# Splitting a group's normalisation over two steps of a fused attention and expert kernel, and moving three other pieces of work beside it

## The chip, the cores and the metric

The kernel runs on one core of a Trainium2 chip. The metric is the device time of one execution in microseconds (us), and the figure compared is the median of several runs.

## The reference

A gated cross-attention block is followed by a mixture of experts with top-1 routing. `x` is 8 batches of 512 tokens by 512, `ctx_768` 8 batches of 512 tokens by 384, all in float32.

```python
q = (layernorm(x) @ Wq + bq)          # 16 heads of 32
k = (ctx @ Wk + bk); v = (ctx @ Wv + bv)
attn = softmax(clip(q @ k.T * scale, -CLAMP, CLAMP))
x = x + tanh(g_xattn) * ((attn @ v) @ Wo + bo)
...
h = gelu(buf[e] @ w1[e] + b1[e]); eo = h @ w2[e] + b2[e]     # 8 experts, capacity 768
x = x + tanh(g_ffn) * y
```

## The kernel before

The program has two halves. The first, `attention`, computes the attention of all batches, the output projection, the second layer norm and the router's logits. The second, `experts`, computes the eight experts. The change touches the first half alone.

**Steps.** Work is laid out by hand in steps. A step s stands for one tile of scores: one head and 128 queries against all 512 keys. A group is four heads of one batch, 16 steps; a batch has four groups, 64 steps; eight batches make 512 steps, and a tail follows. Below, place p of a batch means step 64 b + p. Each engine runs the same loop over s and puts its share of a step into its own queue, in the order of the code; the engines meet only through semaphores. An engine works strictly down its queue, so one waiting instruction holds up all behind it.

**What one step holds.** TensorE (PE): `score(s)`, one matmul into one of two score banks (line L553), which waits until VectorE has read the tile two steps back; `turned_score(s - 22)`, the same scores of an earlier group with keys on the partitions (L564); in every fourth step, at places 2, 6, 10 and so on, `weigh`, the products of the probabilities with the values and with ones into `att_bank` and `sum_bank` (L578, L581); then the fills of the step. VectorE (DVE): `row_max(s)`, the row maximum of the score tile (L772), then whatever else the step lists. ScalarE (ACT): the exponentials of `turned_score`, and the high part of each fill. GpSimd (POOL): a clip of the probabilities and the two small operations of a reciprocal square root. SyncE issues the DMAs, also in the order of the code.

**Fills.** A table `PLAN` gives for each batch at which places TensorE computes the operands that the following groups need: kind x (transposes of the normalised x of the next batch), c (transposes of its context, L476), q, k and v (projections, L486 and L499, in two or three parts on different steps). Every fill gets one of two PSUM banks, alternating in the order in which the fills end (`proj_bank0`, `proj_bank1`). For x, c, q and k ScalarE first writes the rounded high part, and VectorE then the remainder (`low`); a fill may begin only when the `low` of the fill before it in the same bank is done. VectorE does the `low` of a fill one step after the step of the fill, behind that step's `row_max`. Kind m is a small transposition of the row maxima of a finished group, at places 1, 17, 33 and 49.

**Queries and keys.** After its `low`, a q or k tile goes to DRAM in two DMAs of 256 KB (`parts_q`, `parts_k`, L323 and L325) and comes back restacked in three (L336) for the tiles `qs` and `ks`; the first `score` of a group waits for all of them.

**Normalisation.** When a group's last `weigh` is done, VectorE turns the sums (`sumT`), takes the reciprocal (`rinv`), turns that back (`rinvT`) and multiplies `att_bank` by it into `att`. This happens at places 11, 27, 43 and 59. The first `weigh` of the next group, at places 14, 30, 46 and 62, waits for `att_done`, since it overwrites `att_bank`.

**Layer norm of the next batch.** VectorE takes the statistics of `xn` at places 9 to 12 and sums them at 14, GpSimd takes the power at 16, and VectorE finishes at 28 and normalises at 29 to 32.

Of the kernel before, what the change touches and what calls it, by code (L numbers as in the profile page):

```python
# [80 lines left out]
def attention(nc, keep, early, Wo, x, ctx_in, Wq, bq, Wk, bk, Wv, attn_dram, rows_dram):  # L81
# [10 lines left out]
    B, S, C = x.shape  # L92
    CK = ctx_in.shape[2]
    T = S // P
# [5 lines left out]
    GT = HG * T  # L100
    GROUPS = B * CT
    TILES = GROUPS * GT
    BT = CT * GT
    SLOTS, QUADS = 3, 3
    STACK = 3 * 16
    TURN, WEIGH, NORM = 22, 5, 1
# [6 lines left out]
    PLAN = [((0, 1, 3), "q", 1, 0), ((4, 5, 7), "k", 1, 0), ((11, 13), "v", 1, 0)]  # L113
    PLAN += [((16, 17, 19), "q", 2, 0), ((20, 21, 23), "k", 2, 0), ((24, 25, 27), "q", 3, 0), ((28, 29, 31), "k", 3, 0)]
    PLAN += [((32, 33), "v", 2, 0), ((35, 36), "v", 3, 0)]
    PLAN += [((s,), "x", c, 1) for c, s in enumerate((37, 39, 40, 41))] + [((s,), "c", c, 1) for c, s in enumerate((43, 44, 45))]
    PLAN += [((47, 48, 49), "q", 0, 1), ((51, 52, 53), "k", 0, 1), ((60, 61), "v", 0, 1)]
    HEAD = [("x", c) for c in range(CT)] + [("c", c) for c in range(CKT)] + [("q", 0), ("k", 0), ("v", 0)]
    BASE = (B - 1) * BT
    ROUTE = [BASE + r for r in (86, 102, 114)] + [BASE + 16 * b + 78 for b in range(3, B)]  # L120
# [23 lines left out]
    for i, (s, kind, n, b) in enumerate(FILLS):  # L144
        if kind in ("q", "k"):
            g = b * CT + n
# [18 lines left out]
    with ExitStack() as ctx:  # L165
# [26 lines left out]
        v = sb("v", [P, T, C])  # L192
# [125 lines left out]
        def _(sp):  # L318
# [63 lines left out]
            for s in range(-1, LAST):  # L382
                for i in at_step.get(s, []):
                    _, kind, n, b = FILLS[i]
                    if kind == "x" and n == CT - 1 and b + 1 < B:
                        sp.wait_ge(fill_full, i + 1)
                        sp.dma_start(xn[:], xr[b + 1]).then_inc(x_in, 16)
                    if kind == "c" and n == CKT - 1 and b + 1 < B:
                        sp.wait_ge(fill_full, i + 1)
                        sp.dma_start(cx[:], cr[b + 1]).then_inc(ctx_in_s, 16)  # L390
                    if kind == "m":
                        lay_shift(n)
                for i in write_at.get(s, []):
                    write_parts(i)
                for i in read_at.get(s, []):
                    stack(i)
                u = s - TURN - WEIGH - NORM - 1
                if 0 <= u < TILES and u % GT == GT - 1:
                    g = u // GT
                    sp.wait_ge(att_done, g + 1)  # L400
                    sp.dma_start(attn_dram[g], att[g % 2][:]).then_inc(att_out[g % 2], 16)
                for u in range(B):
                    if s == BASE + 16 * u + 32:
                        load_att(u)
                    if s == BASE + ((33, 52, 72)[u] if u < 3 else 16 * u + 39):
                        load_residual(u)
                    if s == BASE + 16 * u + 64:
                        store_x1(u)
# [5 lines left out]
        @block.gpsimd  # L414
        def _(pool):
            def deviation(b):
                pool.wait_ge(aggr_done, (b + 1) * T)
                pool_rsqrt(pool, keep, rsqrt_done, b * 2, mv[:, :, 1], r0[:])

            def clip(n):  # L420
                pool.wait_ge(exp_done, (n + 1) * HG)
                pool.tensor_scalar(prob[n % QUADS][:], prob[n % QUADS][:], 1.0, EXP_FLOOR, ALU.min, ALU.max).then_inc(clipped, 1)  # L422

            def add_bias(b, t):
                pool.wait_ge(res_in[b % 4], 16 * (b // 4 + 1))
                pool.wait_ge(bias_set, 1)
                pool.tensor_tensor(res[b % 4][:, t, :], res[b % 4][:, t, :], bo_b[:], ALU.add).then_inc(biased, 1)

            def row_deviation(b):
                pool.wait_ge(paggr_done, (b + 1) * T)  # L430
                pool.wait_ge(pnewton, 4 * b)
                pool_rsqrt(pool, keep, prsqrt_done, 2 * b, pmv[:, :, 1], pr0[:])

            pool.memset(padrow[:], 0.0).then_inc(pad_made, 1)
            pool.memset(rwT[:], 0.0).then_inc(rwT_cleared, 1)
            pool.wait_ge(pad_made, 1)
            pool.wait_ge(rwT_cleared, 1)
            pool.dma_start(rows_dram[N:N + 1, :], padrow[:]).then_inc(pad_out, 16)
            for i in range(SLOTS):
                pool.memset(f32(ks[i][R3:R3 + 1, :, :]), -1.0).then_inc(minus_made, 1)  # L440
            pool.wait_ge(minus_made, SLOTS)
            pool.wait_ge(keep["made"], MADE)
            deviation(0)
            for s in range(LAST):
                if s % BT == 16 and s // BT + 1 < B:
                    deviation(s // BT + 1)
                u = s - TURN
                if 0 <= u < TILES and u % HG == HG - 1:
                    clip(u // HG)
                for b in range(B):  # L450
                    if 0 <= s - BASE - 16 * b - 46 < T:
                        add_bias(b, s - BASE - 16 * b - 46)
                    if s == BASE + 16 * b + 65:
                        row_deviation(b)
            pool.wait_ge(pad_out, 16)
# [241 lines left out]
        def _(dve):  # L697
            def layernorm_stats(b, t):
                if t == 0:
                    dve.wait_ge(x_in, (b + 1) * 16)  # L700
                dve.bn_stats(stats[:, t, :], xn[:, t, :]).then_inc(stats_done, 1)
# [69 lines left out]
                dve.wait_ge(score_full, s + 1)  # L771
                dve.tensor_reduce(top[g % 2][:, n:n + 1], score_bank[s % 2][:], AX_X, ALU.max).then_inc(top_done, 1)  # L772

            def normalise(g):
                dve.wait_ge(weighed, (g + 1) * T)
                dve.transpose(sumT[:], sum_bank[:]).then_inc(norm, 1)
                dve.wait_ge(norm, 3 * g + 1)
                dve.reciprocal(rinv[:], sumT[:].rearrange("p (q d) -> p q d", d=D)[:, :, 0]).then_inc(norm, 1)
                dve.wait_ge(norm, 3 * g + 2)
                dve.transpose(rinvT[:], rinv[:].unsqueeze(2).to_broadcast([P, S // D, D])).then_inc(norm, 1)  # L780
                dve.wait_ge(norm, 3 * g + 3)
                if g >= 2:
                    dve.wait_ge(att_out[g % 2], 16 * (g // 2))
                dve.tensor_tensor(att[g % 2][:], att_bank[:], rinvT[:], ALU.mult).then_inc(att_done, 1)
# [62 lines left out]
            for s in range(-1, LAST):  # L847
                if 0 <= s < TILES:
                    row_max(s)
                u = s - TURN - WEIGH - NORM  # L850
                if 0 <= u < TILES and u % GT == GT - 1:
                    normalise(u // GT)
                for i in at_step.get(s if s < 0 else s - 1, []) if s else []:
                    if FILLS[i][1:] == ("q", 0, 0):
                        weights_low(2)
# [4 lines left out]
                    if FILLS[i][1:3] == ("k", CT - 1):  # L860
                        b = FILLS[i][3]
# [3 lines left out]
                            dve.tensor_reduce(nan_row[:], nan_acc[:], AX_X, ALU.add).then_inc(nan_s, 1)  # L865
                b, q = s // BT + 1, s % BT
                if 0 <= s and b < B:
                    if q in range(9, 9 + T):
                        layernorm_stats(b, q - 9)
                    if q == 14:  # L870
                        layernorm_sums(b)
                    if q == 28:
                        layernorm_deviation(b)
                    if q in range(29, 29 + T):
                        layernorm(b, q - 29)
# [667 lines left out]
```

## Time and profile before

| what | us |
|---|---|
| median of 3 runs | 1988.55 (1986.46 to 1990.6) |
| profiled execution, its own time | 1984.08 |
| its span, first to last instruction | 1982.4 |
| PE busy in the span | 1804.4 (91%) |
| DVE busy in the span | 1183.0 (60%) |
| ACT busy in the span | 752.9 (38%) |
| mean granted TensorE clock | 0.964 of full |

The profiled execution is one run; the median is that of three others. A busy PE is not PE at its peak, since matmuls are pipelined. The granted clock is the share of 2.4 GHz that TensorE was given; it takes two levels, 1.2 GHz (0.5) and 2.4 GHz (1.0).

### The profile page before, as it was taken

The page shows a single profiled execution, that of the slowest core. Times are in us where ns is not written, and L with a number is a line of the kernel's source. Part 1 is how long each engine was busy: PE and PEld are TensorE (multiplying, and loading weights), DVE is VectorE, ACT ScalarE, POOL GpSimd, SP SyncE. Part 2 cuts the span into 40 slices and gives each one's busy share as a digit, 9 for nine tenths or more (in the row PEclk, how much of TensorE's full clock was granted, in tenths as well). Part 3 has the DMA queues.
Part 4 walks back from the last instruction along what each step waited for, and adds up shares of the span by engine and source line. Part 5 has one row for each costly group of instructions (what it writes and reads, how often), then busy time and mean ns, then how long its engine had stood idle before and what let it go on. Part 6 is the DMA issues. An engine that isn't in the chain of part 4 may idle for free. (4 is left out here: it accounts for less than half of the span.)

```text
span 1982.4 us, 27313 instructions
## 1 busy us (share of the span) xinstructions
PE 1804.4 (91%) x10317; PEld 1355.5 (68%) x10317; DVE 1183.0 (60%) x2040; ACT 752.9 (38%) x1425; POOL 469.8 (24%) x320
## 2 busy tenths in 40 slices
PE   3899999999999999998874999999999999997997
PEld 2555555555555556555654988889888888886996
DVE  3667666666767675778865645554554536465521
ACT  2244544444544444533331423433333325252320
POOL 1132233323232322244321203030131203121001
PEclk9899999999999999999996999999999999999999
DMA  6444545454545434623334634232232414242200
GB/s 207 128 134 134 139 128 144 113 150 115 144 108 154 119 100 112 177 95 134 135 126 124 223 112 141 91 108 100 87 123 86 144 59 142 91 130 94 86 22 32
DMA packets 127997, 237.49 MB, mean 120 GB/s; under 512 B 16711, under 2 KB 21447, under 8 KB 127824
## 3 DMA queue, kind: packets, MB, share of 16 engines
q1 hardware_dynamic: 120144, 214.36, 35.6%
q0 software_dynamic: 7712, 21.09, 3.3%
q8 instruction: 108, 1.77, 0.4%
q14 instruction: 33, 0.27, 0.0%
HBM read 176.35 MB, written 71.63 MB: 125 GB/s over the span
## 5 line engine op out<-in xcount | busy, mean ns | idle before, releaser
L772 DVE TENSOR_REDUCE top<-score_bank 128x1 f32<-128x512 f32 x512 | 348.3, 688 | 268.5 <-PE score_bank L553 268.2
L681 ACT ACTIVATE prob<-turn_bank 128x512 f32<-128x512 f32 x512 | 301.4, 597 | 399.0 <-PE turn_bank L564 398.2
L422 POOL TENSOR_SCALAR prob<-prob 128x2048 f32<-128x2048 f32 x128 | 243.1, 1900 | 567.0 <-ACT prob L681 567.0
L1280 ACT ACTIVATE gel<-up_bank,b1s 128x384 f32<-128x384 f32 x256 | 149.1, 582 | 480.7 <-PE up_bank L1157 459.0
L553 PE MATMUL score_bank<-ks,qs 96*128 96x512 f32 x512 | 231.5, 454 | 37.7 <-DVE top L772 21.3
L1379 DVE CAST hh<-gel 128x768 fp32r<-128x768 f32 x128 | 72.1, 563 | 298.1 <-ACT gel L1280 297.2
L1157 PE MATMUL up_bank<-gTh,w1l 128*128 128x256 f32 (+1 forms) x1024 | 187.5, 306 | 38.0 <-issue 25.8
L553 PEld LDWEIGHTS score_bank<-ks,qs 96*128 96x128 f32 x512 | 98.1, 192 | 172.3 <-issue 103.0
L564 PE MATMUL turn_bank<-qs,ks 97*128 97x512 f32 x512 | 206.9, 404 | 1.0 <-DMA qs<-shift_dram 0.9
L1157 PEld LDWEIGHTS up_bank<-gTh,w1l 128*128 128x128 f32 x1024 | 158.5, 194 | 43.5 <-issue 28.0
L1094 POOL DMA_INDIRECT out<-res,idx_s x48 | 47.5, 990 | 592.5 <-DVE res L1365 587.4
L1157 PE MATMUL up_bank<-gTl,w1h 128*128 128x256 f32 (+1 forms) x1024 | 184.5, 303 | 0.0
L1157 PE MATMUL up_bank<-gTh,w1h 128*128 128x256 f32 (+1 forms) x1024 | 183.2, 301 | 0.0
L1174 PE MATMUL ey_bank<-w2h,hl 128*128 128x512 f32 x576 | 159.9, 399 | 0.0
L1174 PE MATMUL ey_bank<-w2l,hh 128*128 128x512 f32 x576 | 157.6, 395 | 0.0
L1174 PE MATMUL ey_bank<-w2h,hh 128*128 128x512 f32 x576 | 157.6, 395 | 0.0
L1157 PEld LDWEIGHTS up_bank<-gTl,w1h 128*128 128x128 f32 x1024 | 156.5, 193 | 0.0
L1157 PEld LDWEIGHTS up_bank<-gTh,w1h 128*128 128x128 f32 x1024 | 155.7, 192 | 0.0
L578 PE MATMUL att_bank<-prob,v 128*32 128x512 f32 x1024 | 141.9, 627 | 0.0
L581 PE MATMUL sum_bank<-prob,ones 128*32 128x512 f32 x1024 | 135.9, 603 | 0.0
L1088 POOL DMA_INDIRECT xg<-rows_dram,idx_g x42 | 94.8, 2257 | 171.0 <-DVE res L1358 160.3
L1174 PEld LDWEIGHTS ey_bank<-w2h,hh 128*128 128x128 f32 x576 | 107.9, 187 | 26.5
(233 smaller groups left out, 2543.7 us busy)
## 6 DMA issues: line engine op xcount, KB each, us to landing
w1s<-in_L_ffn_w SPq DMA_DIRECT2D x32, 1024.0 KB, 5.0
w2s<-in_L_ffn_w SPq DMA_DIRECT2D x32, 1024.0 KB, 5.2
qs<-parts_q SPq DMA_DIRECT2D x96, 256.0 KB, 4.0
ks<-parts_k SPq DMA_DIRECT2D x96, 256.0 KB, 4.9
xn<-in_x SPq DMA_DIRECT2D x8, 1024.0 KB, 6.6
parts_q<-qh SPq DMA_DIRECT2D x32, 256.0 KB, 2.1
parts_q<-ql SPq DMA_DIRECT2D x32, 256.0 KB, 2.4
parts_k<-kh SPq DMA_DIRECT2D x32, 256.0 KB, 2.6
```

The lines of the kernel that those rows point to most:

```text
L422: pool.tensor_scalar(prob[n % QUADS][:], prob[n % QUADS][:], 1.0, EXP_FLOOR, ALU.min, ALU.max).then_inc(clipped, 1)
L553: pe.matmul(score_bank[s % 2][:], qs[g % SLOTS][0:R3, j, t * P:(t + 1) * P], ks[g % SLOTS][0:R3, j, :], start=True, stop=True).then_inc(sc ...
L564: pe.matmul(turn_bank[u % 2][:], ks[g % SLOTS][0:R3 + 1, j, k * P:(k + 1) * P], qs[g % SLOTS][0:R3 + 1, j, :], start=True, stop=True).then ...
L578: pe.matmul(att_bank[j * D:(j + 1) * D, :], v[:, k, h * D:(h + 1) * D], prob[n % QUADS][:, j, :], start=(k == 0), stop=(k == T - 1))
L581: last = pe.matmul(sum_bank[j * D:(j + 1) * D, :], ones[:, 0:D], prob[n % QUADS][:, j, :], start=(k == 0), stop=(k == T - 1))
L681: act.activation(prob[n % QUADS][:, j, :], turn_bank[u % 2][:], ACT.Exp).then_inc(exp_done, 1)
L772: dve.tensor_reduce(top[g % 2][:, n:n + 1], score_bank[s % 2][:], AX_X, ALU.max).then_inc(top_done, 1)
L1088: pool.indirect_dma_start(xg[:, k, :], None, rows_dram, bass.IndirectOffsetOnAxis(ap=idx_g[:, k:k + 1], axis=0), bounds_check=N, oob_is_er ...
L1157: last = pe.matmul(up_bank[n % 2][:, 0:width], w[:, k, f * P:(f + 1) * P], t[:, k, half * HALF:half * HALF + width], start=(i == 0 and k = ...
L1174: last = pe.matmul(y_bank[k][:], h[:, f, k * P:(k + 1) * P], w[:, f, :], start=(c == 0 and i == 0 and f == 0), stop=(c == CH - 1 and i == ...
L1280: act.activation(gel[f % 2][:, half * HALF:(half + 1) * HALF], up_bank[n % 2][:, 0:HALF], ACT.Gelu, bias=b1s[:, c * FT + f:c * FT + f + 1] ...
L1379: dve.tensor_copy(hh[s][:, f, :], gel[f % 2][:]).then_inc(hh_done, 1)
```

## The change

The normalisation of a group becomes two functions. `turn_sums` keeps the first two of its four operations (`sumT`, `rinv`) and stays at its place. `normalise` keeps the other two (`rinvT`, `att`) and moves to the next step, behind that step's `row_max`. SyncE stores `att` one step later. The context transposes of the next batch move from places 43, 44, 45 to 44, 45, 47, and the first query and key projections of the next batch from (47, 48, 49) and (51, 52, 53) to (48, 49, 51) and (52, 53, 55). The statistics move from places 9 to 12 to 14 to 17, their sums from 14 to 18, GpSimd's power from 16 to 20. The number and size of all operations stay the same.

```diff
@@ PLAN
-    PLAN += [((s,), "x", c, 1) for c, s in enumerate((37, 39, 40, 41))] + [((s,), "c", c, 1) for c, s in enumerate((43, 44, 45))]
-    PLAN += [((47, 48, 49), "q", 0, 1), ((51, 52, 53), "k", 0, 1), ((60, 61), "v", 0, 1)]
+    PLAN += [((s,), "x", c, 1) for c, s in enumerate((37, 39, 40, 41))] + [((s,), "c", c, 1) for c, s in enumerate((44, 45, 47))]
+    PLAN += [((48, 49, 51), "q", 0, 1), ((52, 53, 55), "k", 0, 1), ((60, 61), "v", 0, 1)]
@@ SyncE
-                u = s - TURN - WEIGH - NORM - 1
+                u = s - TURN - WEIGH - NORM - 2
@@ GpSimd
-                if s % BT == 16 and s // BT + 1 < B:
+                if s % BT == 20 and s // BT + 1 < B:
@@ VectorE
-            def normalise(g):
+            def turn_sums(g):
                 dve.wait_ge(weighed, (g + 1) * T)
                 dve.transpose(sumT[:], sum_bank[:]).then_inc(norm, 1)
                 dve.wait_ge(norm, 3 * g + 1)
                 dve.reciprocal(rinv[:], sumT[:].rearrange("p (q d) -> p q d", d=D)[:, :, 0]).then_inc(norm, 1)
+
+            def normalise(g):
                 dve.wait_ge(norm, 3 * g + 2)
...
                 if 0 <= u < TILES and u % GT == GT - 1:
-                    normalise(u // GT)
+                    turn_sums(u // GT)
+                if 0 < u <= TILES and u % GT == 0:
+                    normalise(u // GT - 1)
...
-                    if q in range(9, 9 + T):
-                        layernorm_stats(b, q - 9)
-                    if q == 14:
+                    if q in range(14, 14 + T):
+                        layernorm_stats(b, q - 14)
+                    if q == 18:
                         layernorm_sums(b)
```

VectorE's queue from place 42 to 46 of the first batch, before (`top` is written by `row_max`; `cT` is the `low` of a context tile):

```order
L772 TENSOR_REDUCE top0<-score_bank1 128x1 [waits score_full]
L776 STREAM_TRANSPOSE sumT<-sum_bank 128x512 [waits weighed]
L778 RECIPROCAL rinv<-sumT 128x16 [waits norm]
L780 STREAM_TRANSPOSE rinvT<-rinv 128x512 [waits norm]
L784 TENSOR_TENSOR att0<-att_bank,rinvT 128x512 [waits norm]
L772 TENSOR_REDUCE top0<-score_bank0 128x1 [waits score_full]
L757 TENSOR_TENSOR cT<-proj_bank1,cT 128x512 [waits fill_high]
L772 TENSOR_REDUCE top0<-score_bank1 128x1 [waits score_full]
L757 TENSOR_TENSOR cT<-proj_bank0,cT 128x512 [waits fill_high]
L772 TENSOR_REDUCE top0<-score_bank0 128x1 [waits score_full]
L757 TENSOR_TENSOR cT<-proj_bank1,cT 128x512 [waits fill_high]
```

The same stretch of the change, to place 48:

```order
L776 STREAM_TRANSPOSE sumT<-sum_bank 128x512 [waits weighed]
L778 RECIPROCAL rinv<-sumT 128x16 [waits norm]
L772 TENSOR_REDUCE top0<-score_bank0 128x1 [waits score_full]
L782 STREAM_TRANSPOSE rinvT<-rinv 128x512 [waits norm]
L786 TENSOR_TENSOR att0<-att_bank,rinvT 128x512 [waits norm]
L772 TENSOR_REDUCE top0<-score_bank1 128x1 [waits score_full]
L757 TENSOR_TENSOR cT<-proj_bank1,cT 128x512 [waits fill_high]
L772 TENSOR_REDUCE top0<-score_bank0 128x1 [waits score_full]
L757 TENSOR_TENSOR cT<-proj_bank0,cT 128x512 [waits fill_high]
L772 TENSOR_REDUCE top0<-score_bank1 128x1 [waits score_full]
L772 TENSOR_REDUCE top1<-score_bank0 128x1 [waits score_full,fill_full]
L757 TENSOR_TENSOR cT<-proj_bank1,cT 128x512 [waits fill_high]
```

A `row_max` now stands between the reciprocal and the second transposition, and the last context tile's `low` stands behind the `row_max` of place 48.

TensorE's queue from place 45 to the first part of the query projection, before (place 45's context tile, place 46 with the first `weigh` of a group, place 47 with the projection):

```order
L476 MATMUL proj_bank1<-ident,cx 128x128 [waits fill_low]
L476 MATMUL proj_bank1<-ident,cx 128x128 x3
L553 MATMUL score_bank0<-ks2,qs2 128x512 [waits top_done]
L564 MATMUL turn_bank0<-qs1,ks1 128x512 [waits exp_done]
L578 MATMUL att_bank<-prob1,v 32x512 [waits att_done,clipped]
L578 MATMUL att_bank<-prob1,v 32x512 x3
L581 MATMUL sum_bank<-prob1,ones 32x512 x4
L553 MATMUL score_bank1<-ks2,qs2 128x512 [waits top_done]
L564 MATMUL turn_bank1<-qs1,ks1 128x512 [waits exp_done]
L486 MATMUL proj_bank0<-xTh,wql 128x512 [waits fill_low]
```

Place 47 and 48 of the change, the last context tile and the projection's first part:

```order
L553 MATMUL score_bank1<-ks2,qs2 128x512 [waits top_done]
L564 MATMUL turn_bank1<-qs1,ks1 128x512 [waits exp_done]
L476 MATMUL proj_bank1<-ident,cx 128x128 [waits fill_low]
L476 MATMUL proj_bank1<-ident,cx 128x128 x3
L553 MATMUL score_bank0<-ks0,qs0 128x512 [waits top_done,k_stacked0,q_stacked0]
L564 MATMUL turn_bank0<-qs1,ks1 128x512 [waits exp_done]
L486 MATMUL proj_bank1<-xTh,wql 128x512 [waits fill_low]
```

Before, the projection used `proj_bank0` while the last context tile stood in `proj_bank1`. In the change both use `proj_bank1`, and one step lies between them: the fill m of place 49 now ends ahead of the projection, which shifts the projection to the other bank.

## Rows read from the trace of the kernel before

**Rows 1.** Busy time by stretch: batch 2 and experts (PE, PEld, DVE, ACT, POOL, clock).

```profile
245.20:348.20 103.00, 98.22 (x573) 57.23 (x572) 69.82 (x126) 48.55 (x94) 31.51 (x18) 0.98 0.47 132
1035.00:1982.40 947.40, 869.99 (x5039) 784.32 (x5039) 476.49 (x784) 312.49 (x581) 149.89 (x106) 0.96 0.32 106
```

**Rows 2.** PE's waits in batches 1 to 6: total us, times, longest.

```profile
PE proj_bank L476 <- DVE cT L757: 13.8, 6, 2.3
PE score_bank L553 <- DVE top L772: 12.5, 24, 1.0
PE score_bank L553 <- issue: 0.5, 1, 0.5
```

**Rows 3.** Timeline of PE in batch 2, places 13 and 14: start, us.

```profile
264.06 0.40 PE L553 MATMUL score_bank<-ks,qs 96*128 96x512 f32 x1
264.52 1.24 PE L499 MATMUL proj_bank<-wv,cT 128*128 128x256 f32 x9
266.80 0.50 PE L553 MATMUL score_bank<-ks,qs 96*128 96x512 f32 x1 [1.03 <-DVE top L772]
```

**Rows 4.** Timeline of DVE in batch 2, places 11 and 12.

```profile
263.09 0.70 DVE L776 STREAM_TRANSPOSE sumT<-sum_bank 128x512 f32<-128x512 f32 x1
263.83 0.25 DVE L778 RECIPROCAL rinv<-sumT 128x16 f32<-128x16 f32 x1
264.12 0.71 DVE L780 STREAM_TRANSPOSE rinvT<-rinv 128x512 f32<-128x512 f32 x1
264.87 0.69 DVE L784 TENSOR_TENSOR att<-att_bank,rinvT 128x512 f32<-128x512 f32 x1
...
266.07 0.67 DVE L772 TENSOR_REDUCE top<-score_bank 128x1 f32<-128x512 f32 x1
```

**Rows 5.** Timeline of PE and DVE in batch 2, places 42 to 45.

```profile
312.37 1.06 PE L578 MATMUL att_bank<-prob,v 128*32 128x512 f32 x8
314.22 0.50 PE L553 MATMUL score_bank<-ks,qs 96*128 96x512 f32 x1
316.07 0.48 PE L553 MATMUL score_bank<-ks,qs 96*128 96x512 f32 x1
318.35 0.68 DVE L757 TENSOR_TENSOR cT<-proj_bank,cT 128x512 fp32r<-128x512 f32 x1
319.09 0.93 PE L476 MATMUL proj_bank<-ident,cx 128*128 128x128 f32 x4 [2.31 <-DVE cT L757]
```

**Rows 6.** Busy time over places 45 and 46, batches 1 and 2, and sum of seven.

```profile
214.67:220.60 5.93, 3.62 (x27) 1.38 (x26) 5.33 (x11) 2.85 (x9) 1.89 (x1) 1.00 0.45 133
316.07:323.59 7.52, 5.21 (x27) 1.93 (x25) 5.42 (x11) 2.96 (x9) 1.89 (x1) 0.77 0.51 176
...
sum 47.51, PE 31.37 PEld 12.05 DVE 37.67 ACT 20.42 POOL 13.25; mean PE 4.48 PEld 1.72 DVE 5.38 ACT 2.92 POOL 1.89
```

**Rows 7.** Timeline of PE in batch 2, place 62.

```profile
345.13 0.50 PE L553 MATMUL score_bank<-ks,qs 96*128 96x512 f32 x1 [0.45 <-DVE top L772]
```

**Rows 8.** Busy time over places 11 to 15, batches 1 and 2.

```profile
160.54:168.49 7.95, 6.92 (x49) 4.54 (x46) 6.62 (x16) 2.88 (x5) 2.93 (x4) 1.00 0.54 135
261.95:269.88 7.93, 6.89 (x48) 4.54 (x45) 6.62 (x16) 2.88 (x5) 2.92 (x4) 1.00 0.57 133
```

**Rows 9.** Restacking DMAs of the second group's keys, batches 1 and 2: issue and landing.

```profile
L336 SPq DMA_DIRECT2D ks<-parts_k x3: 318/432/433, 162.4 to 163.3; - x3
...
DMA to landing us min/median/max: 3.0/3.9/4.5
L336 SPq DMA_DIRECT2D ks<-parts_k x3: 318/432/433, 262.4 to 263.3; - x3
...
DMA to landing us min/median/max: 3.3/4.1/4.8
```

**Rows 10.** Second write of each query and key tile (L325), 48 DMAs of batches 1 to 6.

```profile
DMA to landing us min/median/max: 2.0/2.4/4.7
```

**Rows 11.** PE's waits in the last batch's 64 steps.

```profile
PE score_bank L553 <- DVE top L772: 6.9, 3, 3.8
```

## The prediction

> **What bounds the kernel now.** I read the busy time by stretch first, then TensorE's waits over batches 1 to 6, then the timeline around each wait. A batch takes about 103 us, of which TensorE is busy 98 and VectorE 70 [rows 1]. TensorE is therefore the bound, and a change of order can give back only its idle time and the time it spends at a low clock. The experts' 947 us [rows 1] are not touched. In batches 1 to 6 TensorE waits 13.8 us, six times 2.3, for the remainder of a context tile, and 12.5 us in 24 waits, four a batch, for `row_max` [rows 2]. Both come from the normalisation: its four operations start at 263.09, 263.83, 264.12 and 264.87 [rows 4], so VectorE's next operation starts 2.4 us after the first, and everything behind it is late by that much.
>
> **Place 13.** `score(14)` starts at 266.80 after a wait of 1.03 [rows 3]: it needs `row_max(12)`, which stands behind the whole normalisation and one statistics operation and starts at 266.07 [rows 4]. In the change it stands behind the first two operations only. From 263.09 these take 0.74 + 0.25, so `row_max(12)` starts near 264.1 and ends near 264.8; TensorE is ready at 265.77 (266.80 less 1.03). The whole wait goes. The second half then runs from 264.7 to 266.2, just in time for the `weigh` at place 14, which is ready about 0.65 after `score(14)`, at 266.4. Gain: 6 x 1.03 = 6.2 us (batches 1 to 6).
>
> **Place 61.** The wait of 0.45 [rows 7] is the same thing: `score(62)` needs `row_max(60)`. It goes, but here `weigh` follows at once and `att` is later by one `row_max`. Counted from `score(59)`, `att` is done at 4.23 and `weigh` is ready at 4.16 to 4.3, so up to 0.07 comes back. Gain 0.38 in batches 0 to 6, 2.7 us.
>
> **Places 29 and 30.** The two waits left of a batch's four make 12.5/6 - 1.03 - 0.45 = 0.60 us [rows 2, 3, 7]. The first is for `row_max(28)`, which comes earlier; the second is for `row_max(29)`, behind the normalisation, a `low` and the layer norm's small operations. This sum of VectorE work is the same in any order, so TensorE meets it one step later: no gain.
>
> **Places 43 to 48.** Before, the third context tile waits 2.31 for the first one's `low`, which starts at 318.35 behind the normalisation [rows 5]. The change removes that wait and makes three others. I count from `score(43)` (314.22). VectorE starts independent operations 0.60 apart (264.87 to 266.07 are two [rows 4]); a `row_max` starts 0.45 to 0.54 after its score; `score` and `turned_score` hold TensorE for 0.46 (264.06 to 264.52 [rows 3]); a context step takes 0.92 (314.22 to 316.07 are two); from the start of `weigh` to the next score it is 1.85 (312.37 to 314.22 [rows 5]).
> VectorE: `row_max(43)` 0.54, sums turned 1.15, reciprocal 1.89, `row_max(44)` 2.13 to 2.82, second transposition 2.73, product 3.48 to 4.17, `row_max(45)` 4.08, first `low` 4.68, `row_max(46)` 5.29, second `low` 5.89.
> TensorE: `score(44)` 0.57, `score(45)` 1.48, ready for `score(46)` at 2.39, but `row_max(44)` lets it go at 2.88: wait 0.49. `weigh` is ready at 3.53 and waits for `att` until 4.23: 0.70. `score(47)` 6.08, last context tile, `score(48)` 7.0. The query projection is ready at 7.46. It now has the bank of that last tile, whose `low` stands behind `row_max(47)` (6.62) and `row_max(48)` (7.47): it runs from 8.08 to 8.75, and the projection starts at 8.81: wait 1.35.
> The three waits sum to 2.54, against 2.31: the wait is moved on, not removed. Loss 0.2 in each of seven batches, 1.4 us. As the `low` also needs ScalarE's high part, the last wait could be longer; from below, VectorE could be a little ahead: bounds -0.5 to +0.8 a batch, -3.5 to +5.6 us.
>
> **The clock.** Over places 45 and 46 a batch takes 5.93 us at a granted clock of 1.00 (batch 1), or 7.52 at 0.77 (batch 2) [rows 6]. Three of batches 0 to 6 are like the first and four like the second, so the four cost 47.51 - 7 x 5.93 = 6.0 us more. The fall to 1.2 GHz comes just after the wait of 2.31. After a wait of 1.03, at place 13, the clock stays at 1.00 over the stretch [rows 8]. The longest new wait, 1.35, lies nearer to that: I take it that the clock no longer falls, a gain of 6.0. Bounds: it falls in all seven, a loss of 4.5 (7 x 1.5 - 6.0), or in none.
>
> **Transfers.** `score(16)` needs the second group's keys. In batch 2 their last DMA is issued at 263.3 and lands 4.8 later, 1.8 us before `score(16)` (269.88); in batch 1 it is 163.3 + 4.5 against 168.49, 0.7 us [rows 8, 9]. The other batches, read alike, have 1.3, 2.0 and 1.8 us left, and one has none and already waits 0.5 [rows 2]. With `score(16)` 1.03 earlier, batch 1 waits about 0.35 and the last one 1.03 more: 1.4 us of the 6.2 come back. The next batch's first keys now have the places 52, 53 and 55, as the second group's have 4, 5 and 7, and the eight steps behind each hold the same work (two `weigh`, two value parts). I give them the same risk over seven batches, with a little less cover: 2.0 us. Together 3.4; bounds 0 and 8.9, all of places 13 and 61.
> The spread comes from the writes: 2.0 to 4.7 us to landing, median 2.4 [rows 10]. The Trainium skill ("DMA: Bandwidth & Descriptors", section "Anatomy of one DMA — SWDGE (gpsimd) path") gives a fixed part of about 2.0 us plus the bytes over 436 GB/s. By that a write of 256 KB would always take an estimated 2.6 us, nothing would come back, and the sum would be 3.4 us better; the trace's 4.7 speaks against it, and these DMAs are SyncE's, not the queue for which it is stated.
>
> **The last batch.** It has no next batch's fills, but waits 6.9 us in three places for `row_max` [rows 11], behind the normalisation and the splitting of `att` for the output projection. Half the normalisation (1.4 us) leaves the path to `score(46)` and `score(62)`; `weigh` then waits for the rest, of which 0.7 stays. Gain 2 x 0.7 = 1.4 us, bounds 0 and 3.
>
> **At no cost.** Statistics at 14 to 17: VectorE needs 1.2 a step with its `row_max`, 4.8 us, while the steps of places 14 to 17 take TensorE about 6.0; without that cover 0.6 a step would show. Their sums at 18 and GpSimd's power at 20 are ten and eight steps ahead of their use at 28. The store of `att` one step later moves past no other DMA that is ready, and `att` has two buffers.
>
> **Sum.** 6.2 + 2.7 - 1.4 + 6.0 - 3.4 + 1.4 = 11.5 us off the profiled execution's 1984.1, 1972.6, that is 0.58%. The median of the runs lies 4.5 us above that execution; 0.58% off 1988.55 is **1977.0**.
>
> **The rivals.**
> *The clock falls as often as before.* For: the three new waits lie within 6.5 us and make 2.5 together. Against: none is longer than 1.35. The sum is 5.5: 1983.0.
> *The transfers take back all of places 13 and 61.* For: one batch of six already waits for them, and one has only 0.7 left. Against: four have 1.3 or more. Gain 6.0: 1982.5.
> *The transfers take back nothing.* Each write lands after its usual 2.4 us and the restacking is always in time. Gain 14.9: 1973.6. Against: 4.7 was seen. The constant cost of the Trainium skill's page on DMA, above, would make it so.
> *Slower: the projection at place 48 waits long for its bank.* One mechanism: the `low` of the last context tile, behind two `row_max` and ScalarE's high part. Each microsecond of it costs 7 us, and a wait as long as the old one lowers the clock as before (6.0). From 2.1 instead of 1.35 on (5.3 + 6.0) the gain is gone; at 2.8 it is 16.2 us worse than forecast: 1993.2. Against: in my count ScalarE is done before VectorE comes to it.
>
> **How the numbers follow.** Chances: forecast 0.50, with its own range 1971 to 1982; clock 0.17; transfers take all 0.12; transfers take nothing 0.10; slower 0.11. The range reaches from a little below the no-give-back case, with the last batch's upper bound, to the case in which clock and transfers both fail (1977.0 + 6.0 + 5.5 = 1988.5, the time before): 1968 to 1989. What a measurement can tell from no change is about 0.2%, 4 us. Forecast and no give-back lie well beyond that (0.60); of the two cases near 1983 (0.29) I count 0.12 as same, for the bounds of places 43 to 48, and 0.05 of the forecast too; a little of them goes to slower. Faster 0.70, same 0.18, slower 0.12.
>
> **What would show it.** In the trace after: no wait for `row_max` at places 13 and 61; at 45 no wait of 2.31, but waits of about 0.5 before `score(46)`, 0.7 before `weigh` and 1.35 before the projection of place 48; a clock of 1.00 over places 43 to 49 in nearly all batches; a few short waits for keys at places 16 and 64. I am wrong if the projection waits 2 us or more, if the clock falls behind it, or if keys are waited for in most batches.

## The result, and the profile after

The change makes the kernel faster: a median of 1963.67 us (1958.84 to 1968.43, 4 runs) against 1988.86 (1986.46 to 1990.6, 4 runs), a ratio of 0.988 (95% interval 0.985 to 0.991). The forecast was 1977.0 and the range 1968 to 1989: the sign was right, the gain is about twice the one forecast, and the time lies just below the range. A second measurement of the same kernel gave 0.986 (0.985 to 0.988).

The page of the kernel after, its engines (of before they stand in the small table):

```profile
PE 1799.2 (91%) x10317; PEld 1357.8 (69%) x10317; DVE 1172.4 (60%) x2040; ACT 750.4 (38%) x1425; POOL 468.8 (24%) x320
```

The profiled execution took 1968.43, the slowest of its four runs, 15.7 less than that of before. TensorE is busy 5 us less with the same 10317 matmuls; the rest of that difference is idle time.

Where the time went is seen when the program is cut at the first score of batch 0, at that of batch 7, at the last score, and at the end. Busy time by stretch (window and its length, then PE, PEld, DVE, ACT, POOL with their instructions, granted clock, DMA share, GB/s), of before: batches 0 to 6, the last batch, place 13 and place 61 of batch 2, places 43 to 58 of batch 1.

```profile
47.23:757.77 710.54, 670.25 (x3869) 396.71 (x3870) 482.34 (x864) 326.57 (x635) 209.25 (x120) 0.98 0.47 130
757.77:877.48 119.71, 112.74 (x614) 66.02 (x612) 83.54 (x132) 50.05 (x93) 41.77 (x23) 0.94 0.39 111
264.06:269.31 5.25, 4.21 (x30) 2.12 (x28) 4.70 (x12) 2.28 (x4) 2.21 (x3) 1.00 0.74 178
342.98:347.64 4.66, 4.21 (x32) 2.13 (x30) 3.31 (x6) 1.79 (x3) 1.89 (x1) 1.00 0.50 127
212.82:237.87 25.05, 22.67 (x134) 12.35 (x130) 16.79 (x29) 12.32 (x26) 7.33 (x4) 1.00 0.50 156
```

The same stretches of after:

```profile
47.59:744.71 697.12, 660.79 (x3870) 394.42 (x3870) 479.48 (x864) 324.30 (x636) 209.27 (x120) 0.99 0.48 132
744.71:857.32 112.61, 110.34 (x614) 65.67 (x614) 77.35 (x129) 49.62 (x92) 38.27 (x21) 0.95 0.42 118
261.93:265.92 3.99, 3.99 (x30) 2.15 (x28) 3.76 (x7) 2.17 (x4) 1.90 (x1) 1.00 1.03 250
338.25:342.20 3.95, 3.95 (x31) 2.06 (x30) 3.07 (x6) 1.68 (x3) 1.90 (x1) 1.00 0.97 246
211.20:236.46 25.26, 23.09 (x134) 12.60 (x131) 16.61 (x29) 12.18 (x26) 7.45 (x4) 1.00 0.50 155
```

Batches 0 to 6 give 13.4 us (710.54 - 697.12) and the last batch 7.1 (119.71 - 112.61). In the second profile of the change it is 14.1 and 7.9 (696.46 and 111.78). Places 13 and 61 have lost all idle time, and the same 30 matmuls at place 13 are busy 0.22 us less as well (4.21 and 3.99). Places 43 to 58 are 0.21 longer, though idle 0.21 less: TensorE is busy 0.42 longer there. In the last batch TensorE is idle 4.7 us less and busy 2.4 less.

PE's waits in batches 1 to 6 of after, against [rows 2]:

```profile
PE proj_bank L486 <- DVE cT L757: 7.3, 6, 1.2
PE score_bank L553 <- DVE top L772: 6.2, 12, 0.8
PE att_bank L578 <- DVE att L786: 4.2, 6, 0.7
PE score_bank L553 <- issue: 1.7, 2, 1.1
```

The wait of 2.3 for the first context tile is gone. In its place stand the query projection's for the bank (1.2), `weigh`'s for `att` (0.7) and a short one for `row_max`. Of four waits a batch for `row_max` two are left, 0.85 at place 31 and 0.20 at place 46.

VectorE in batch 2, places 11 and 12, after, against [rows 4]. The `row_max` (L772) that lets `score(14)` go starts 0.93 us after `sumT` is begun (261.89 - 260.96), where it was 2.98 (266.07 - 263.09).

```profile
260.96 0.70 DVE L776 STREAM_TRANSPOSE sumT<-sum_bank 128x512 f32<-128x512 f32 x1
261.70 0.25 DVE L778 RECIPROCAL rinv<-sumT 128x16 f32<-128x16 f32 x1
261.89 0.69 DVE L772 TENSOR_REDUCE top<-score_bank 128x1 f32<-128x512 f32 x1
262.50 0.70 DVE L782 STREAM_TRANSPOSE rinvT<-rinv 128x512 f32<-128x512 f32 x1
263.23 0.69 DVE L786 TENSOR_TENSOR att<-att_bank,rinvT 128x512 f32<-128x512 f32 x1
```

PE in batch 2, places 46 to 48, after: the three new waits, 0.20, 0.69 and 1.22, in the square brackets.

```profile
313.62 0.51 PE L553 MATMUL score_bank<-ks,qs 96*128 96x512 f32 x1 [0.20 <-DVE top L772]
...
315.05 1.07 PE L578 MATMUL att_bank<-prob,v 128*32 128x512 f32 x8 [0.69 <-DVE att L786]
...
319.76 0.73 PE L486 MATMUL proj_bank<-xTh,wql 128*128 128x512 f32 x2 [1.22 <-DVE cT L757]
```

The clock over places 44 to 49, batches 0 to 6, of after (the first of them) and then of before (batches 1 and 2, and the sum of seven; the places hold other fills, so only the clocks compare):

```profile
111.33:122.17 10.84, 8.73 (x51) 5.33 (x49) 8.52 (x15) 5.58 (x13) 2.06 (x2) 1.00 0.47 165
...
```

```profile
213.76:224.95 11.19, 8.88 (x53) 5.59 (x51) 8.31 (x15) 5.56 (x13) 1.99 (x2) 1.00 0.48 160
315.16:327.94 12.78, 10.47 (x53) 6.14 (x51) 8.41 (x15) 5.67 (x13) 1.98 (x2) 0.87 0.39 137
...
sum 84.32, PE 68.18 PEld 41.50 DVE 58.55 ACT 39.32 POOL 13.89; mean PE 9.74 PEld 5.93 DVE 8.36 ACT 5.62 POOL 1.98
```

All seven batches of after read 1.00, four of before 0.86 or 0.87, each 1.4 to 1.6 us longer than the other three.

### The profile page after: what moved, and what is told of

It reads as the page before. It is cut to its first block and busy times, and to the rows that moved or that the text cites. A ratio compares the mean times of both kernels' runs of the same rounds, so it can differ in the third digit from the quotient of the medians.

```text
span 1966.7 us, 27313 instructions
## 1 busy us (share of the span) xinstructions
PE 1799.2 (91%) x10317; PEld 1357.8 (69%) x10317; DVE 1172.4 (60%) x2040; ACT 750.4 (38%) x1425; POOL 468.8 (24%) x320
## 5 line engine op out<-in xcount | busy, mean ns | idle before, releaser
L772 DVE TENSOR_REDUCE top<-score_bank 128x1 f32<-128x512 f32 x512 | 347.0, 684 | 256.8 <-PE score_bank L553 255.7
L422 POOL TENSOR_SCALAR prob<-prob 128x2048 f32<-128x2048 f32 x128 | 243.2, 1900 | 542.7 <-ACT prob L681 542.7
L553 PE MATMUL score_bank<-ks,qs 96*128 96x512 f32 x512 | 226.3, 444 | 30.3 <-DMA ks<-parts_k 16.7
L1178 PEld LDWEIGHTS ey_bank<-w2l,hh 128*128 128x128 f32 x576 | 108.0, 188 | 26.4
```

Source lines behind the costliest of these rows:

```text
L553: pe.matmul(score_bank[s % 2][:], qs[g % SLOTS][0:R3, j, t * P:(t + 1) * P], ks[g % SLOTS][0:R3, j, :], start=True, stop=True).then_inc(sc ...
L1178: last = pe.matmul(y_bank[k][:], h[:, f, k * P:(k + 1) * P], w[:, f, :], start=(c == 0 and i == 0 and f == 0), stop=(c == CH - 1 and i == ...
```

## The experiments

The theory was the forecast's own mechanism, VectorE's order around the normalisation; the rivals, that the fills' places or the statistics' places bring the gain. For the last batch, whose gain the forecast did not explain, two causes stood against each other: the length of the normalisation, and the clip of GpSimd that runs beside the operation behind it. No kernel here leaves out any computation. All ratios are to the kernel before, with 95% intervals.

**The change again.**

> The changed kernel once more, unaltered. In its first profile the batches 0 to 6 are 13.4 us shorter than before and the last batch's 64 steps 7.1 us, where 10.1 and 1.4 were forecast; the tail behind it is 3.4 us longer. Theory of the clock: the first profile and its timed runs (1958.8 to 1968.4) differ by where TensorE's clock falls behind step 512, so a second profile has the same step times in batches 1 to 6 (within 0.1 us, transfers apart) and differs by up to 5 us behind them; the ratio to the kernel before comes out at 0.988 to 0.992. Rival, the profiled difference of 15.7 us is the whole effect and the medians were lucky: ratio 0.992, and the spread of the runs is under 3 us.

1959.29 us (1957.48 to 1960.96), ratio 0.986 (0.985 to 0.988), before 1986.71. The gain stands, a little larger than the 0.988 to 0.992 expected; the rival, by which the first medians were lucky (0.992), is not borne out.

**The split alone.** Normalisation in two parts, and `att` stored a step later; fills and statistics as before.

```diff
-                u = s - TURN - WEIGH - NORM - 1
+                u = s - TURN - WEIGH - NORM - 2
...
-                    normalise(u // GT)
+                    turn_sums(u // GT)
+                if 0 < u <= TILES and u % GT == 0:
+                    normalise(u // GT - 1)
```

> Only the normalisation is split and the store of att moved a step; all fills and statistics stay. Theory (the waits as counted): the waits of place 13 (1.03) and 61 (0.45) go, the wait of 2.31 at place 45 stays at about 2.3, since the same VectorE work stands before the context tile's remainder, and with it the clock's falls; the last batch gains its whole 7 us, as the splitting of att no longer runs beside GpSimd's clip. 10 to 14 us faster, ratio 0.993 to 0.995. Rival (the gain comes from the moved context transposes): under 6 us.

1963.34 us, 0.988 (0.986 to 0.990): nearly the whole gain, and some 23 us instead of the 10 to 14 expected. Batches 0 to 6 take 699.51, 11.0 less than before, and the last batch 112.43, 7.3 less. PE's waits in batches 1 to 6:

```profile
PE proj_bank L476 <- DVE cT L757: 12.7, 6, 2.1
PE att_bank L578 <- DVE att L786: 2.9, 6, 0.5
```

The wait for the context tile stays, at 2.12 instead of 2.31, and the clock falls behind it in three of seven batches. Places 43 to 58 are 24.88 where it does not. The wait at place 13 goes only in part. The first `weigh` of place 14 now waits 0.49 for `att`, since a statistics operation still stands between the reciprocal and `row_max(12)` and makes the second half late. Places 13 and 14 together become 0.76 shorter, where the whole change makes them 1.26 shorter.

**The fills' places alone.**

```diff
-enumerate((43, 44, 45))]
-    PLAN += [((47, 48, 49), "q", 0, 1), ((51, 52, 53), "k", 0, 1), ((60, 61), "v", 0, 1)]
+enumerate((44, 45, 47))]
+    PLAN += [((48, 49, 51), "q", 0, 1), ((52, 53, 55), "k", 0, 1), ((60, 61), "v", 0, 1)]
```

> Only the context transposes and the first query and key projections are moved; the normalisation stays whole. Theory: score(46) then waits about 1.9 for row_max(44), and the projection at place 48 about 1.35 for its bank, 3.2 in place of 2.31, so 6 us lost, and 0 to 6 won back where the clock no longer falls: ratio 0.999 to 1.003. Rival (the moved transposes are what pays): 4 us or more faster, ratio below 0.998.

1986.62 us, 0.999 (0.997 to 1.001). PE's waits in batches 1 to 6:

```profile
PE score_bank L553 <- DVE top L772: 22.8, 30, 1.7
PE proj_bank L486 <- DVE cT L757: 7.3, 6, 1.2
```

One wait of 2.31 has become two, of 1.72 for `row_max` behind the whole normalisation and of 1.22 for the bank. The clock falls in none of the seven batches, and the longer waits take that back.

**The statistics' places alone.**

```diff
-                if s % BT == 16 and s // BT + 1 < B:
+                if s % BT == 20 and s // BT + 1 < B:
...
-                    if q in range(9, 9 + T):
-                        layernorm_stats(b, q - 9)
-                    if q == 14:
+                    if q in range(14, 14 + T):
+                        layernorm_stats(b, q - 14)
+                    if q == 18:
```

> Only the statistics, their sums and GpSimd's power are moved. Theory: the statistics operation between the normalisation and row_max(12) leaves the path, so the wait at place 13 falls from 1.03 to about 0.43, in six batches; 3 to 4 us faster, ratio 0.998. Rival (statistics were hidden): no change at place 13, ratio 1.000.

1986.58 us, 1.000 (0.998 to 1.002). PE's waits in batches 1 to 6, and the sum of the clock's stretch, places 44 to 49 of batches 0 to 6:

```profile
PE proj_bank L476 <- DVE cT L757: 13.8, 6, 2.3
PE score_bank L553 <- DVE top L772: 8.9, 24, 0.5
```

```profile
110.52:123.38 12.86, 10.56 (x53) 5.76 (x51) 8.30 (x15) 5.55 (x13) 1.99 (x2) 0.87 0.39 134
...
sum 88.17, PE 72.02 PEld 40.20 DVE 58.17 ACT 39.09 POOL 13.90; mean PE 10.29 PEld 5.74 DVE 8.31 ACT 5.58 POOL 1.99
```

Expected was a ratio of 0.998. The wait at place 13 falls from 1.03 to 0.44, as expected, since one statistics operation less stands ahead of `row_max`, and the waits for it from 12.5 to 8.9. In this profile the clock falls in six batches instead of four, which costs 3.9 (88.17 - 84.32) and hides it.

**The projection without its wait.** The forecast's longest new wait is that for the bank. With the context tiles at 44, 45, 46 and the projections back at their old places the query projection gets the other bank again.

```diff
-enumerate((44, 45, 47))]
-    PLAN += [((48, 49, 51), "q", 0, 1), ((52, 53, 55), "k", 0, 1), ((60, 61), "v", 0, 1)]
+enumerate((44, 45, 46))]
+    PLAN += [((47, 48, 49), "q", 0, 1), ((51, 52, 53), "k", 0, 1), ((60, 61), "v", 0, 1)]
```

> The change with its projections put back to (47, 48, 49) and (51, 52, 53) and the context transposes at 44, 45, 46, so that the projection no longer shares a bank with the tile just before it. Theory (the wait of 1.21 at place 48 is the bank's, and the keys' waits at place 64 come from the later projection): no wait at 48, none at place 64; a batch without waits for keys falls from 99.65 to about 98.2 us; 9 to 12 us faster than the change, ratio to the kernel before 0.980 to 0.983. Rival (VectorE is simply behind there and the wait moves on to places 49 or 50): under 3 us faster than the change.

1949.07 us, 0.982 (0.980 to 0.984). Places 43 to 58 of batch 1, and places 28 to 31:

```profile
206.46:230.15 23.69, 22.72 (x134) 12.55 (x131) 16.62 (x29) 12.31 (x26) 7.34 (x4) 1.00 0.53 164
181.73:188.68 6.95, 6.10 (x35) 3.52 (x34) 6.78 (x14) 2.97 (x6) 1.90 (x1) 1.00 0.74 202
```

23.69 against 25.26: the wait for the bank is gone, and the clock stays up.

**And the last wait for `row_max`.** To this, the finish of the next layer norm (`layernorm_deviation`) is moved away from the normalisation of places 27 and 28.

```diff
-                    if q == 28:
+                    if q == 25:
                         layernorm_deviation(b)
```

> As the kernel before it in this list, and the layer norm's four small operations on VectorE moved from place 28 to 25. Theory: they are what stands before row_max(29) beside the normalisation, so the wait of 0.85 at place 31 goes, 1.0 us with the restart in each of seven batches; 6 to 8 us faster than without it, ratio 0.977 to 0.980. Rival (the wait is for the normalisation's second half): the wait stays, no change.

1943.06 us, 0.978 (0.976 to 0.980), the best of all. Places 28 to 31 of batch 1:

```profile
182.23:188.26 6.03, 6.03 (x34) 3.56 (x33) 5.96 (x11) 2.97 (x6) 1.90 (x1) 1.00 0.86 244
```

No idle time is left there, 0.92 less than above.

**The last batch: which order?** In before, on a step with a whole normalisation, the splitting of `att` for the output projection (`split_low`, L796) stands behind it. Here it stands ahead; the normalisation stays whole.

```diff
+                whole = 0 <= u < TILES and u % GT == GT - 1
+                for b in range(B):
+                    if whole and 42 <= s - BASE - 16 * b < 42 + CT:
+                        split_low(b, s - BASE - 16 * b - 42)
-                if 0 <= u < TILES and u % GT == GT - 1:
+                if whole:
                     normalise(u // GT)
...
-                    if 42 <= q < 42 + CT:
+                    if not whole and 42 <= q < 42 + CT:
```

> The kernel before, with one difference in the last batch and the tail: where the splitting of att and a whole normalisation fall on one step (places 43, 59 and one step of the tail), the splitting stands ahead of the normalisation. VectorE's work and what stands before the next row_max are the same. Theory (the splitting runs long, 2.41 and 2.13 us for 0.67, because GpSimd's clip runs beside it): it takes 0.67 to 1.2 there, the waits of 3.81 and 2.87 in the last batch fall by 1.0 to 1.7 each, and the last batch's 64 steps from 119.7 to 115 to 117 us; ratio 0.998. Rival (it is the sum of VectorE's work before row_max): waits and last batch unchanged, ratio 1.000.

1978.0 us, 0.996 (0.994 to 0.998). The last batch takes 112.98, against 119.71 before and 112.61 after: without any split of the normalisation, 6.7 of the 7.1 us, and less time than the 115 to 117 expected. (Its batches 0 to 6 take 713.6, with five falls of the clock.) The timeline shows how. Before, around `score(46)` of the last batch (POOL's clip, the splitting, and the score):

```profile
837.82 1.89 POOL L422 TENSOR_SCALAR prob<-prob 128x2048 f32<-128x2048 f32 x1 [4.03 <-ACT prob L681]
837.85 2.41 DVE L796 TENSOR_TENSOR xTl<-xn,xTh 128x512 fp32r<-128x512 f32 x1
...
840.91 0.50 PE L553 MATMUL score_bank<-ks,qs 96*128 96x512 f32 x1 [3.81 <-DVE top L772]
```

With the splitting first:

```profile
835.68 0.67 DVE L796 TENSOR_TENSOR xTl<-xn,xTh 128x512 fp32r<-128x512 f32 x1
838.02 1.90 POOL L422 TENSOR_SCALAR prob<-prob 128x2048 f32<-128x2048 f32 x1 [4.03 <-ACT prob L681]
838.05 0.69 DVE L784 TENSOR_TENSOR att<-att_bank,rinvT 128x512 f32<-128x512 f32 x1
839.39 0.50 PE L553 MATMUL score_bank<-ks,qs 96*128 96x512 f32 x1 [2.08 <-DVE top L772]
...
758.12:871.10 112.98, 109.01 (x615) 65.42 (x613) 78.70 (x131) 50.05 (x93) 39.05 (x22) 0.97 0.40 117
```

And after, where half the normalisation stands ahead of `row_max` and the splitting:

```profile
823.12 0.63 DVE L798 TENSOR_TENSOR xTl<-xn,xTh 128x512 fp32r<-128x512 f32 x1
824.40 0.50 PE L553 MATMUL score_bank<-ks,qs 96*128 96x512 f32 x1 [0.55 <-DVE top L772]
824.56 1.89 POOL L422 TENSOR_SCALAR prob<-prob 128x2048 f32<-128x2048 f32 x1 [4.03 <-ACT prob L681]
825.84 1.93 PE L578 MATMUL att_bank<-prob,v 128*32 128x512 f32 x8 [0.70 <-DVE att L786]
```

The same operation of VectorE takes 0.63 to 0.67 alone and 2.41 beside GpSimd's clip. It ends at 840.26, and the clip at 839.71. The same happens ahead of `score(62)`, where the splitting takes 2.13 beside the next clip. With the splitting first the waits of 3.81 and 2.87 fall to 2.08 and 1.41, by the 3.2 us that the two splittings lost.

The other half of the 6.7 is TensorE's clock. Places 46 and 62, behind the two waits, in before, with the splitting first, and in after (two lines each):

```profile
840.91:845.10 4.19, 4.19 (x19) 0.89 (x19) 3.91 (x6) 0.60 (x1) 2.98 (x2) 0.59 0.52 198
872.76:877.48 4.72, 4.72 (x18) 1.10 (x18) 3.96 (x5) 0.60 (x1) 3.83 (x3) 0.50 0.00 0
839.39:841.91 2.52, 2.52 (x18) 0.71 (x18) 2.48 (x5) 0.60 (x1) 1.84 (x2) 1.00 0.84 203
868.59:871.10 2.51, 2.51 (x19) 0.71 (x19) 2.51 (x4) 0.60 (x1) 2.43 (x3) 1.00 0.13 47
824.40:829.36 4.96, 4.26 (x19) 0.98 (x19) 4.89 (x8) 0.68 (x2) 4.30 (x3) 0.66 0.49 120
854.02:857.32 3.30, 2.60 (x20) 0.80 (x19) 3.27 (x5) 0.60 (x1) 3.22 (x2) 1.00 0.21 79
```

Behind the waits of 3.81 and 2.87 the granted clock is 0.59 and 0.50, and the same work keeps TensorE busy for 4.19 and 4.72 us; with the splitting first it is 1.00, and the work takes 2.5. Over the whole last batch TensorE is busy 112.74 in before and 109.01 with the splitting first. In after the clock still falls at place 46 (0.66); in the second profile of the change it does not (2.66 at 1.00).

**Is it the clip?** To tell this from another cause of the 2.41, in before the two clips of the last batch wait until the splitting is done.

```diff
                 pool.wait_ge(exp_done, (n + 1) * HG)
+                for i in range(2):
+                    if n == (BASE + 16 * i + 41 - TURN) // HG:
+                        pool.wait_ge(att_low, CT * i + 2)
```

> The kernel before, with one wait added on GpSimd: the two clips that ran beside the long splittings of att in the last batch (steps of places 41 and 57) wait until that splitting is done. VectorE's queue is that of before, whole normalisation first. Theory (the splitting is long only because GpSimd's clip runs beside it): it takes 0.67 instead of 2.41 and 2.13, the next row_max starts 1.5 to 1.7 earlier, the waits of 3.81 and 2.87 fall to 2.1 and 1.4, and the last batch's 64 steps go from 119.7 to 114 to 117 us; ratio 0.996 to 0.998. Rival (the splitting waits for something of its own, such as its high part from ScalarE): it stays above 2 us and the last batch, with later clips, is no shorter.

1984.96 us, 0.999 (0.997 to 1.000), the last batch 117.26, just above the 114 to 117 expected. POOL and DVE around the same place (L799 and L425 are the lines L796 and L422 of before):

```profile
840.94 0.68 DVE L799 TENSOR_TENSOR xTl<-xn,xTh 128x512 fp32r<-128x512 f32 x1
841.78 3.92 POOL L425 TENSOR_SCALAR prob<-prob 128x2048 f32<-128x2048 f32 x2 [10.83 <-DVE xTl L799]
843.87 2.37 DVE L799 TENSOR_TENSOR xTl<-xn,xTh 128x512 fp32r<-128x512 f32 x1
```

The splitting takes 0.68 again, in its old place behind the whole normalisation; but the clip, now later, lies on the next splitting, and that one takes 2.37. It ends at 846.24, the clips at 845.70. The price goes with the clip, which settles the cause of the 2.41; moved this way it is only passed on.

**The change without the fills' moves.**

```diff
-enumerate((44, 45, 47))]
-    PLAN += [((48, 49, 51), "q", 0, 1), ((52, 53, 55), "k", 0, 1), ((60, 61), "v", 0, 1)]
+enumerate((43, 44, 45))]
+    PLAN += [((47, 48, 49), "q", 0, 1), ((51, 52, 53), "k", 0, 1), ((60, 61), "v", 0, 1)]
```

> The change without its moved fills: split normalisation and moved statistics, context transposes at 43, 44, 45. Theory: the wait of 2.1 at place 45 stays and the clock falls behind it in three to six of seven batches, 1.5 us each; no wait at places 14, 48 and 62; apart from the clock a batch is no longer than in the change (99.4 to 99.7 us), so it is 4 to 8 us slower than the change, ratio 0.988 to 0.991. Rival (the moved fills gain nothing, clock included): same as the change, ratio 0.986 to 0.987.

1963.96 us, 0.989 (0.987 to 0.992). With the wait of 2.12 left in place the clock falls in four of seven batches. The interval overlaps that of the whole change (0.985 to 0.988), so the medians do not settle what the fills' moves are worth. In the profile batches 0 to 6 take 698.42, against 697.12 and 696.46 with the moves, 1.3 and 2.0 less. The moves save the clock's falls, some 1.6 each. They pay 0.38 a batch at places 43 to 58 (25.26 against 24.88), and some 2 us in all for keys at place 64, where this kernel has no wait. Against the split alone, `weigh` no longer waits for `att` at place 14, and places 13 and 14 are again 1.26 shorter than before.

## Why the prediction was right in its direction, with a gain half as large as the real one

**Place 13: right, a size off.** The wait went, as did the order of events: `row_max(12)` stands behind two operations only, and the second half is in time for `weigh`. Places 13 and 14 are 1.26 shorter in batches 1 to 6, not 1.03: 7.6 instead of 6.2. **Place 61** likewise: 0.71 in seven batches instead of 0.38, 5.0 instead of 2.7; the 0.07 that should come back at `weigh` is not in the trace. In both the forecast counted a wait at its recorded length, and PE was also busy longer with the matmuls beside it, 0.22 at place 13 and 0.26 at place 61. Together the two terms were 3.7 too small.

**Places 29 and 30: right.** The two waits are one of 0.85 at place 31, and places 28 to 31 take as long as before, 6.95.

**Places 43 to 48: the waits right in kind, the price by luck.** There are three waits of 0.20, 0.69 and 1.21 to 1.22 for the forecast 0.49, 0.70 and 1.35. The stretch is 0.21 a batch longer, for a forecast 0.2, but not for its reason. The forecast had the waits grow from 2.31 to 2.54; they fell to 2.11, and TensorE was busy 0.42 longer instead (22.67 and 23.09), which the forecast had not counted.

**The clock: right.** No fall in any of seven batches, in both profiles of the change. The stretches that fell before were 1.4 to 1.6 longer, four of them, some 6.0 together. Whether four falls are usual for the kernel before is taken up under the sum. The rival in which it falls as often as before needs the old wait: it is true of the split alone and of the change without the fills' moves, three and four falls of seven.

**Transfers: right.** Waits for keys at places 16 and 64 of 0.58, 1.08 and 1.85 in batches 1 to 7 after, where before had 0.53 once. The profile names no releaser for them, but the last restacking DMA ahead of the longest, issued at 739.8, landed 4.8 later, at 744.6, and the score started at 744.71. The steps there are 3.6 longer in all, 1.6 at place 16 and 2.0 at place 64, for the forecast 1.4 and 2.0. In the second profile the waits are 0.55, 0.56, 0.85 and 1.02, and the steps 0.9 and 2.2 longer. Neither rival, all taken or nothing, is borne out. The rule of the Trainium skill that was weighed there ("DMA: Bandwidth & Descriptors", section "Anatomy of one DMA — SWDGE (gpsimd) path") would have had no such wait, if it held for SyncE's DMAs; the trace has three.

These terms, -7.6 - 5.0 + 1.5 - 6.0 + 3.6, make -13.5; batches 0 to 6 lost 13.4.

**The last batch: the step that failed.** It said: "Half the normalisation (1.4 us) leaves the path to `score(46)` and `score(62)`; `weigh` then waits for the rest, of which 0.7 stays. Gain 2 x 0.7 = 1.4 us, bounds 0 and 3." The waits of `weigh` are 0.70 each, as it said. But the gain is 7.1 and 7.9, far beyond the upper bound. Two things are missing.

First, the step counted the normalisation's own length and took the 6.9 us of waits [rows 11] to be made of such lengths. The splitting behind it, 0.67 alone, took 2.41 ahead of `score(46)` and 2.13 ahead of `score(62)`, because the normalisation had pushed it under the clip: 3.2 us. Both rows were there to read before the change. Second, it put TensorE's clock behind these waits at nothing, though before ran places 46 and 62 at 0.59 and 0.50. The busy time of the last batch fell by 2.4 and 3.7 us in the two profiles of the change (112.74 to 110.34 and 109.01). With the 1.4 of the forecast the terms make 7.0 and 8.3. The order alone, without the split, gives 6.7: 3.0 of waits and 3.7 of clock.

The trace agrees with the Trainium skill ("SBUF — State Buffer", section "Who interferes with whom"): a VectorE instruction with two SBUF inputs contends with a GpSimd instruction that reads SBUF, and the ports that they share are an exclusive lock. Both inputs of the splitting, `xn` and `xTh`, lie in SBUF; the clip began 0.03 ahead of it in before, and the splitting ended 0.55 behind the clip, in the experiment with the later clip 0.54. The operands matter in the trace too. In the experiment with the splitting first `att`, of whose inputs `att_bank` lies in PSUM, starts 0.03 behind the clip and takes its usual 0.69.

**Sum.** 20.5 and 22.0 us are placed in the two profiles, against the one profile of before. The medians differ by 25.2 and 27.4, so 4.7 and 5.4 are left. A part is likely the clock at places 44 to 49. The forecast took its four falls from one profile, which lies 4.5 below the median of its runs. The three other profiles with the same wait of 2.31 have six, five and five falls and take 88.17, 87.70 and 87.72 there instead of 84.32, 3.4 to 3.9 more. No second profile of before was taken, so this is not shown. The part behind the last score brings nothing that can be told from scatter: it takes 1104.9 in before and 1104.2 to 1110.6 in the other four profiles with a whole normalisation, 1109.4 and 1102.6 in the two of the change and 1098.5 to 1105.9 in the other four with a split one.

**At no cost: right, and needed for place 13.** Moved alone, statistics, sums and power changed nothing that can be measured in the medians. But the split alone makes places 13 and 14 only 0.76 a batch shorter, 4.5 us in six; the move of the statistics gives the other 3.1 of the 7.6, since it lets the second half be done when `weigh` is ready.

## What to carry to other kernels

Where one engine feeds two consumers in a strict queue, cut a long sequence at the point after which another consumer is already late, and put that consumer's work into the cut: here a `row_max` between the two halves of a normalisation, with the statistics out of its way, took TensorE's idle time at places 13 and 61 of every batch. Before a wait is priced by the lengths of the work ahead of it, compare each length with that of the same operation elsewhere in the trace; where one is three times as long, look at what runs beside it on the other engines; here its order against that was worth more than the normalisation's own length. A long wait can cost twice: here the work behind it ran at the lower clock, which cost as much as the wait's excess. When a fill is moved, look up which buffer it then gets: the same change with the projection in the other bank gave 0.982 instead of 0.986, and with the last short wait removed 0.978.

## What the runs showed of the hardware

VectorE's subtraction of two SBUF tiles, 0.63 to 0.68 us, takes 2.41, 2.13 and 2.37 when it starts just behind GpSimd's clip of another tile (1.89), and ends 0.55, 0.54 and 0.54 behind it. A product with one input in PSUM, started 0.03 behind such a clip, takes its usual 0.69. Steps of TensorE from which a wait of 1.03 or 0.45 is taken become shorter by 1.26 or 0.71.

At places 44 to 49 of batches 0 to 6 TensorE's clock fell behind a wait of 2.31 in four of seven batches (before), in six (statistics alone) and in five (splitting first, later clip), behind one of 2.12 in three and four, and in none where the waits were 1.72 and 1.22 or shorter. The length of the wait alone does not decide it. In the last batch the clock stayed at 1.00 at places 46 and 62 behind waits of 2.08 and 1.41 (splitting first), and read 0.66 at place 46 of after, around waits of 0.55 and 0.70.
